# All low-order remainders on VectorE, the residual as a product with the identity

**Profile.** How to read it: one execution, slowest core, us unless ns; L and a number is a source line. 1 busy time by engine, 2 the same in 40 slices (tenths; PEclk the granted TensorE clock), 3 DMA queues, 4 the chain that set the end, 5 groups by cost and what they waited for, 6 DMA issues and landing times.

```text
span 122.8 us, 1472 instructions; the slowest of 8 cores (116.1 to 122.8 us)
## 1 busy us (share of the span) xinstructions
PE 95.6 (78%) x507; PEld 71.8 (58%) x507; DVE 94.2 (77%) x127; ACT 66.9 (55%) x113; POOL 55.0 (45%) x36
## 2 busy tenths in 40 slices
PE   6489988999659822999946999999506999999800
PEld 6386756776337502687724787789405767865500
DVE  0024968899669998999999999997997579788160
ACT  4044749584198994019980799968026468320020
POOL 1000000069203699912569382999970089900010
PEclk9999999999999995589999999999975599999997
DMA  2989999999999999997970997940000000000004
GB/s 54 248 266 312 314 350 340 352 331 328 328 350 354 348 344 330 287 307 268 292 250 25 256 290 295 418 196 0 0 0 0 0 0 0 5 0 0 0 4 146
DMA packets 7446, 24.52 MB, mean 200 GB/s; under 512 B 976, under 2 KB 1456, under 8 KB 7440
## 3 DMA queue, kind: packets, MB, share of 16 engines
q1 hardware_dynamic: 7168, 24.14, 60.5%
q10 hardware_dynamic: 272, 0.30, 0.9%
HBM read 23.97 MB, written 0.46 MB: 199 GB/s over the span
## 4 chain that ended last, share of the span: by engine, by line
DVE 21%; DMA 20%; PE 19%; issue 15%; POOL 13%; ACT 7%; POOLq 0%; DVEq 0%; ACTq 0%
DMA w_raw<-w_all 15%; PE bank L298 6%; POOL w_raw L1046 6%; DVE ln L850 5%; DMA ident<-identity 5%; ACT w_hi L592 4%; DVE k_mix L772 4%; DVE w_lo L751 3%; POOL w_lo L1027 3%; PE bank L308 2%; PE bank L490 2%; PE bank L315 2%; DVE prob L796 2%; POOL b_lo L1027 2%; PE bank L375 2%
## 5 line engine op out<-in xcount | busy, mean ns | idle before, releaser
L1027 POOL TENSOR_TENSOR w_lo<-w_raw,w_hi 128x1024 fp32r<-128x1024 f32 x14 | 37.4, 2684 | 52.5 <-ACT w_hi L592 52.5
L592 ACT ACTIVATE w_hi<-w_raw 128x1024 fp32r<-128x1024 f32 x40 | 41.6, 1055 | 13.4 <-DMA w_raw<-w_all 10.2
L751 DVE TENSOR_TENSOR w_lo<-w_raw,w_hi 128x1024 fp32r<-128x1024 f32 x26 | 33.2, 1297 | 5.6 <-ACT w_hi L592 5.5
L298 PE MATMUL bank<-w_hi,xz_hi 128*112 128x512 f32 x48 | 20.5, 427 | 3.3 <-ACT w_hi L592 3.3
L298 PE MATMUL bank<-w_hi,xz_lo 128*112 128x512 f32 x48 | 19.9, 414 | 0.0
L308 PE MATMUL bank<-w_lo,xz_hi 128*112 128x512 f32 x48 | 15.2, 419 | 0.5 <-POOL w_lo L1027 0.3
L298 PEld LDWEIGHTS bank<-w_hi,xz_hi 128*112 128x112 f32 x48 | 9.0, 187 | 7.8 <-issue 5.3
L298 PEld LDWEIGHTS bank<-w_hi,xz_lo 128*112 128x112 f32 x48 | 9.0, 187 | 2.5
L610 ACT ACTIVATE prob<-prob,shift 112x112 f32<-112x112 f32 x16 | 6.0, 377 | 6.9 <-DVE shift L789 6.9
L308 PEld LDWEIGHTS bank<-w_lo,xz_hi 128*112 128x112 f32 x48 | 7.8, 180 | 3.0 <-POOL w_lo L1027 1.1
L751 DVE TENSOR_TENSOR xz_lo<-bank,xz_hi 128x448 fp32r<-128x448 f32 x4 | 2.5, 620 | 7.5 <-ACT xz_hi L592 7.5
(11 more groups left out here) (120 smaller groups left out, 188.2 us busy)
## 6 DMA issues: line engine op xcount, KB each, us to landing
w_raw<-w_all SPq DMA_DIRECT2D x40, 512.0 KB, 14.5
ct<-ctx_tok SPq DMA_DIRECT2D x3, 512.0 KB, 19.5
b_raw<-lora_b_bias SPq DMA_DIRECT2D x1, 512.0 KB, 8.0
x_in_sb<-x_tok SPq DMA_DIRECT2D x1, 448.0 KB, 5.5
a_raw<-lora_a SPq DMA_DIRECT2D x1, 256.0 KB, 7.5
out<-y SPq DMA_DIRECT2D x2, 112.0 KB, 2.5
out<-y ACTq DMA_DIRECT2D x1, 224.0 KB, 2.5
tables<-rotary_causal SPq DMA_DIRECT2D x1, 112.0 KB, 14.7
```

The lines of the kernel that those rows point to most:

```text
L298: pe.matmul(ACC[g][0:S, :], a[:, k, :], w_hi[c % RING][:, kk, :], start=(k == 0 and a is hi), stop=False)
L592: return act.activation(to, frm, ACT.Copy)
L751: return dve.tensor_tensor(to, a, b.bitcast(F32), ALU.subtract)
L1027: return pool.tensor_tensor(to, a, b.bitcast(F32), ALU.subtract)
```

**Starting point.**

| | before |
|---|---|
| time, median of 3 runs | 123.11 us (122.35 to 123.33) |
| span of the profiled execution, slowest core | 122.8 us |
| spans of the eight cores | 116.1 to 122.8 us |
| TensorE busy | 95.6 us, 78% |
| VectorE busy | 94.2 us, 77%, 127 instructions |
| ScalarE busy | 66.9 us, 55% |
| GpSimd busy | 55.0 us, 45%, 36 instructions |
| granted TensorE clock, 90 to 100 us | 0.66 |

**Task.**

```python
# per core: x (112, 1024), ctx (375, 1024)
x = layernorm(x + attention(x))        # 16 heads, rotary, causal, Wq Wk Wv Wo 1024x1024
a = x @ ctx.T
x = layernorm(x + softmax(a) @ ctx)    # cross attention without projections
y = x @ weight.T + bias                # 1024x1024
y = y + where(use_lora, (x @ A.T) @ Bw.T, 0)   # rank 16, adapter chosen by batch element
x = layernorm(x + y)
```

**Change tried.** VectorE makes all 40 weight remainders, all three of ct and those of a_raw and b_raw. GpSimd keeps three memsets and the three powers. The identity is no longer added to the last matrix: two products of the identity with a half of z2 open the two accumulations of the last stage. ScalarE rounds chunks 32 to 39 in another order and b_raw later; VectorE's order is laid out anew.

```diff
-HI_A = [0, 1, ..., 31, 34, 33, 32, 35, 37, 36, 38, 39]
-REST_V = [0, 1, 2, 3, 4, 5, 6, 7, 8, 10, 12, 13, 14, 15, 17, 23, 27, 28, 29, 31, 34, 35, 36, 37, 38, 39]
-REST_P = [9, 11, 16, 18, 19, 20, 21, 22, 24, 25, 26, 30, 33, 32]
+HI_A = list(range(CHUNKS))
+REST_V = list(range(CHUNKS))
...
# TensorE
-            pe.wait_ge(ct_rest_p, 2)
+            pe.wait_ge(ct_rest_v, 2)
...
-                                 start=(k == 0 and a is hz_hi and w is w_hi), stop=...)
+                return pe.matmul(..., start=False, stop=...)
+            def add_residual(n):
+                pe.wait_ge(z_set, 3 + n)
+                pe.wait_ge(cp_rest, 2)
+                pe.matmul(ACC[8 + n][0:S, :], ident[0:S, 0:S], z2[:, half(n)], start=True, stop=False)
...
+            add_residual(0)
             for k in range(GROUP):
                 pe.wait_ge(z_rounded, 3 + k // KK)
                 ffn(0, k, hz_hi, w_hi)
             turn_z(3, z2)
+            add_residual(1)
...
# ScalarE
-            round_w(34, 33)
+            round_w(32, 33)
+            round_z(1, xz_hi)
             round_a()
-            round_z(1, xz_hi)
-            round_b()
...
-            round_w(32, 35)
+            round_w(34, 35)
             round_z2(0)
             round_z2(1)
-            round_w(37)
+            round_w(36)
             round_z(3, hz_hi)
-            round_w(36, 38, 39)
+            round_b()
+            round_w(37, 38, 39)
...
# VectorE, between 39 us and 90 us: rest_w(16), (18) to (22), (24) to (26), (30) and rest_ct(0) go in between
# VectorE, from the end of the first norm on
             rest_z(1, xz_hi, xz_lo)
             set_back(0)
-            choose()
+            rest_ct(1)
             cross_top(0)
-            rest_w(34)
+            rest_ct(2)
+            rest_w(32)
             cross_top(1)
             rest_cp(0)
             cross_below()
             cross_invert()
             rest_cp(1)
+            rest_w(33)
             add_mix(0, 0)
             add_mix(1, 0)
             add_mix(0, 1)
             add_mix(1, 1)
             rest_z(2, hz_hi, hz_lo)
+            rest_z(3, hz_hi, hz_lo)
+            rest_w(34)
             stat(1, z2, 0)
             stat(1, z2, 1)
-            rest_z(3, hz_hi, hz_lo)
+            measure(1)
             rest_w(35)
-            measure(1)
+            choose()
+            rest_low(0)
+            keep_deviation()
+            rest_low(1)
             rest_w(36)
-            keep_deviation()
-            rest_w(37, 38)
             keep_low()
-            rest_w(39)
+            rest_w(37, 38, 39)
...
# GpSimd
-            rest_w(9, 11, 16, 18, 19, 20, 21, 22, 24, 25, 26, 30)
-            add_diag(32)
-            add_diag(33)
-            rest_ct(0)
             power(0)
-            rest_ct(1)
-            rest_w(33)
-            rest_low(0)
-            rest_w(32)
-            add_diag(38)
-            rest_low(1)
-            add_diag(39)
             power(1)
             power(2)
```

More of the change, by code:

```diff
@@ L52 @@
 TOP = 229344
-HI_A = [0, 1, 2, 3, 4, 5, 6, 7, 8, 9, 10, 11, 12, 13, 14, 15, 16, 17, 18, 19, 20, 21, 22, 23, 24, 25, 26, 27,
-        28, 29, 30, 31, 34, 33, 32, 35, 37, 36, 38, 39]
-HI_V = []
-REST_V = [0, 1, 2, 3, 4, 5, 6, 7, 8, 10, 12, 13, 14, 15, 17, 23, 27, 28, 29, 31, 34, 35, 36, 37, 38, 39]
-REST_P = [9, 11, 16, 18, 19, 20, 21, 22, 24, 25, 26, 30, 33, 32]
[L63 to L67, removed]
+HI_A = list(range(CHUNKS))
+REST_V = list(range(CHUNKS))
 def build(nc, x_tok, w_all, ctx_tok, lora_a, lora_b_bias, starts, route, rotary_causal, identity, out):
@@ L176, in build @@
         cweighed = sem("cweighed")
-        x_rest, w_rounded_v, w_rest_v = sem("x_rest"), sem("w_rounded_v"), sem("w_rest_v")
+        x_rest, w_rest_v = sem("x_rest"), sem("w_rest_v")
         qk_mixed, qk_rotated = sem("qk_mixed"), sem("qk_rotated")
@@ L190, in build @@
         warm_set, y_ready = sem("warm_set"), sem("y_ready")
-        pad_set, w_rest_p, diag_added = sem("pad_set"), sem("w_rest_p"), sem("diag_added")
-        ct_rest_p, low_rest, rstd_set = sem("ct_rest_p"), sem("low_rest"), sem("rstd_set")
+        pad_set, low_rest, rstd_set = sem("pad_set"), sem("low_rest"), sem("rstd_set")
         y_ready_a = sem("y_ready_a")
@@ L215, in wait_hi @@
         def wait_hi(engine, c):
[L217 to L220, removed]
+            engine.wait_ge(w_rounded_a, HI_A.index(c) + 1)
         def wait_rest(engine, c):
[L224 to L227, removed]
+            engine.wait_ge(w_rest_v, REST_V.index(c) + 1)
         def wait_consumed(engine, c):
@@ L240, in wait_whole @@
         def wait_whole(engine, c):
[L242 to L245, removed]
+            wait_raw(engine, c)
             if c >= RING:
@@ L523, in _ @@
             pe.wait_ge(cp_rounded, CC)
-            pe.wait_ge(ct_rest_v, 1)
+            pe.wait_ge(ct_rest_v, CC)
             mix(1, 0, (2,), hi_terms)
@@ L540, in ffn @@
                     wait_rest(pe, c)
-                return pe.matmul(ACC[8 + n][0:S, :], a[:, k, :], w[c % RING][:, kk, :],
-                                 start=(k == 0 and a is hz_hi and w is w_hi), stop=(n == 1 and k == KT - 1 and w is w_lo))
+                return pe.matmul(ACC[8 + n][0:S, :], a[:, k, :], w[c % RING][:, kk, :], start=False, stop=(n == 1 and k == KT - 1 and w is w_lo))
+            def add_residual(n):
+                pe.wait_ge(z_set, 3 + n)
+                pe.wait_ge(cp_rest, 2)
+                pe.matmul(ACC[8 + n][0:S, :], ident[0:S, 0:S], z2[:, half(n)], start=True, stop=False)
             def low_rank():
@@ L757, in rest_w @@
                              w_hi[c % RING][:, :, :]).then_inc(w_rest_v, 1)
[L759 to L762, removed]
             def mix_qk(g):
@@ L865, in rest_ct, with rest_low @@
                 subtract(ct_lo[c][:, :], ct[c][:, :], ct_hi[c][:, :]).then_inc(ct_rest_v, 1)
+            def rest_low(which):
+                dve.wait_ge(low_rounded, which + 1)
+                lo, raw, hi = ((a_lo[:, :, :], a_raw[:, :, :], a_hi[:, :, :]),
+                               (b_lo[0:RB, :], b_raw[0:RB, :], b_hi[0:RB, :]))[which]
+                subtract(lo, raw, hi).then_inc(low_rest, 1)
             def cross_top(p):
@@ L951, in _ @@
             rotate_qk(1)
-            rest_w(10)
+            rest_w(9, 10)
             mask_and_top(0)
             mask_and_top(1)
-            rest_w(12, 13)
+            rest_w(11, 12, 13)
             normalise(0)
@@ L958, in _ @@
             mix_qk(2)
-            rest_w(17)
+            rest_w(16)
             mix_qk(3)
@@ L962, in _ @@
             rotate_qk(3)
-            centre_ct(0)
+            rest_w(17, 18)
             mask_and_top(2)
@@ L966, in _ @@
             mask_and_top(3)
+            rest_w(19)
+            centre_ct(0)
             keep_prob_t(0)
             normalise(2)
+            rest_w(20)
+            normalise(3)
             centre_ct(1)
-            normalise(3)
-            rest_w(23)
+            rest_w(21, 22, 23)
             rest_cf(0)
@@ L974, in _ @@
             keep_prob_t(1)
+            rest_w(24)
             centre_ct(2)
@@ L977, in _ @@
             rest_heads(1)
-            rest_w(27, 28, 29)
+            rest_w(25, 26, 27, 28)
             add_attention(0)
@@ L982, in _ @@
             rest_z(0, xz_hi, xz_lo)
-            rest_w(31)
-            rest_ct(2)
+            rest_w(29, 30, 31)
+            rest_ct(0)
             add_attention(1)
@@ L1025, in _ @@
         def _(pool):
[L1026 to L1052, removed]
             def power(i):
@@ L1061, in _ @@
             pool.wait_ge(pad_set, 3)
-            pool.wait_ge(ident_in, 16)
-            rest_w(9, 11, 16, 18, 19, 20, 21, 22, 24, 25, 26, 30)
-            add_diag(32)
-            add_diag(33)
-            rest_ct(0)
-            power(0)
-            rest_ct(1)
-            rest_w(33)
-            rest_low(0)
-            rest_w(32)
-            add_diag(38)
-            rest_low(1)
-            add_diag(39)
+            power(0)
             power(1)
```

**After the run.** The edit cost 6.3% of the run time.

| | before | after |
|---|---|---|
| time, median of 4 runs | 123.22 us (122.35 to 123.40) | 131.00 us (130.43 to 132.97) |
| ratio after to before | | 1.063, 95% interval 1.055 to 1.071 |
| spans of the eight cores | 116.1 to 122.8 us | 126.0 to 128.6 us |
| VectorE busy, slowest core | 94.2 us | 93.9 us |
| GpSimd busy, slowest core | 55.0 us | 3.0 us |

The ratio leaves out the run of 132.97 us, in which one core lagged behind the others, and in the profile of the kernel with a's and b's remainders back on GpSimd cores 0 to 3 lagged behind cores 4 to 7.

A forecast was written before the change was run, and what follows sets the result against it. The prediction took the path to run through VectorE, over 90% busy in most slices from 20 to 105 us, and waits GpSimd causes in it. Sum: 123.1 - 4.5 + 7.9 = 126.5 us; predicted 126, between 120.8 and 129.5.

The forecast's parts named there:

- the gain up to z2: From the start until z2 is whole: a gain of about 4.5 us.
- the half clock behind the wait for b's remainder: TensorE in the tail, after standing still for b's remainder: the stall may bring half clock back, costing 1 us.
- VectorE's own stretching goes away: VectorE operations stretched beside GpSimd: they add up to 18 us, against about 21 us of remainders given to VectorE.
- Up to z1 the two cancel: Up to 84 us: stretching saves some 12 us, eleven remainders or so cost 13, so these cancel.
- Behind z1 the gain: Column shrinks from 5.85 to 0.2 us, z2 about 4 us earlier; TensorE's gap shrinks, half clock may go, another 1 to 2.
- The low-rank product waits for b's remainder: Tail: nearly 9 us of VectorE work ahead of the low-rank product, so TensorE stands still for some 4.
- Chunk 37's remainder behind t's costs 1.5 us: Tail: chunk 37's remainder stands behind t's on VectorE, another 1.5 us.
- The residual products hide in the stall: Tail, TensorE: the two residual products, 0.86 us each, hide in the stall.
- The strongest way to the other side: Without stretching VectorE runs ahead from 40 us, z2 comes 8 us earlier, the tail loses 6: 121 us.

**Why the direction was right and the size too small.**

The kernel became 6.3% slower (131.00 against 123.22 us) because VectorE, alone with all remainders, hands two of them late to the last stage: b's, which the low-rank product (x @ A.T) waits for, and that of weight chunk 37. TensorE stands still for them and then runs at half clock. From z2 whole to TensorE's last product (the tail) it takes 25.3 us instead of 14.7 on the median core. With only those two repaired (a's and b's remainders back on GpSimd, chunks 37 and 38 ahead of the remainder of t, the low-rank result) and the rest of the change kept, the kernel took 121.79 us, 1.4% less than the kernel before (interval 0.7 to 2.1%). I had forecast 126 us with a range to 129.5, so the time fell outside. Two terms were off by some 2 us each: the gain up to z2, forecast at 4.5 us, was 2.2, and the half clock behind the wait for b's remainder, forecast at 1 us, cost 3.1.

**VectorE's own stretching goes away: right.** The prediction took it that VectorE gets about as much time back as it is given. Busy time went from 94.2 to 93.9 us with 14 more weight remainders. The k_mix pair fell from 5.07 to 0.76 us and the column of the first norm from 5.85 to 0.16. The Trainium skill, SBUF — State Buffer, section "SBUF: two separate sides", describes one port pair that VectorE and GpSimd share as "an **exclusive lock**, not a bandwidth split", taken by a VectorE operation with two SBUF inputs against a GpSimd one that reads SBUF. The traces agree in which operations stretch: k_mix and the normalising product have two SBUF inputs, and the mask, with one input in PSUM, stays at 0.62 us in both. They agree in the length too. In the kernel before, the column of the first norm started at 85.33 us and ended at 91.18, when the last of three GpSimd subtractions in a row ended (91.16):

```profile
85.28 2.37 POOL L1027 TENSOR_TENSOR ct_lo<-ct,ct_hi 128x1024 fp32r<-128x1024 f32 x1
...
89.91 1.25 POOL L1027 TENSOR_TENSOR a_lo<-a_raw,a_hi 128x512 fp32r<-128x512 f32 x1
```

The centring of ct, with one SBUF input, stretched too (1.91 us beside GpSimd, 0.75 after); the page also names operations in a two-port mode, and no run here shows in which mode it ran. VectorE's weight remainders, with two SBUF inputs as well, hardly stretched (median 1.22 us in both). Where they met GpSimd's, GpSimd's took longer: in the kernel before, 56 of its 112 weight remainders on the eight cores overlapped one of VectorE's and took 2.85 us at the median, the others 2.40. So on VectorE it is the small operations that paid.

**Up to z1 the two cancel: wrong on seven cores of eight.** The prediction took it that up to the first norm shorter operations save what the added remainders cost. I read it from the profiled core, the slowest, where z1 was whole at 83.0 us; there it came 1.4 us earlier (81.6). That execution was a long one: in the four runs after the change the time is 1.8 to 1.9 us above the longest span, so by this estimate it took some 124.6 us, above every timed run of the kernel before (at most 123.4). The median core had z1 at 77.9 us and has it at 81.9: +4.1 us. k_mix ends 5.7 us earlier (45.6 to 39.9), but by the first remainder of the context tiles the lead is 1.6 us. From there to z1 VectorE has four weight remainders more, 1.14 us apart, and then itself waits for TensorE ahead of z1's first sum, by 2.5 us at the median (1.05 to 3.88), where no core waited before. Just before, TensorE had stood still for the remainder of chunk 25, until 67.6 to 71.1 us, for 2.7 us on seven cores and 1.1 us on the eighth. On six cores the clock fell to half in or behind that wait, and there VectorE waited 2.4 to 3.9 us for z1's first sum; on the other two, 1.05 and 1.06. That is the same chain as in the tail: a late remainder, a standstill, half clock. On core 1, TensorE's group from the page of the kernel after, with its idle time, and VectorE's wait:

```profile
L288 PE MATMUL bank<-w_lo,hz_hi 128*112 128x512 f32 x16 | 5.2, 418 | 3.5 <-DVE w_lo L738 3.5
...
76.21 0.69 DVE L837 TENSOR_TENSOR z<-bank,x_in_sb 112x512 f32<-112x512 f32 x1 [2.63 <-PE bank L288]
```

No run tested this wait by itself.

Behind z1 the gain came as forecast, and somewhat more: z1 to z2 fell by 5.9 us, the gap of 5.59 us and the half clock behind it are gone (granted clock 1.00 from 76 to 96 us on core 1). Together z2 comes 2.2 us earlier on the median core, and not the 4.5 of the forecast. With the early weight remainders back on GpSimd the median z1 came at 76.9 us.

**The low-rank product waits for b's remainder: right.** I counted nearly 9 us of VectorE's work ahead of it and a stall of some 4. It was 9.11 us on every core (3.30 before), the stall 4.38.

**Half clock behind the stall costs 1 us: the step of the tail that failed.** It costs two to three. On core 1 TensorE ran from 106.3 to 112.4 us at a granted clock of 0.50, its weight products 0.43 us apart instead of 0.24: half of 6.1 us, 3.1, is lost. With the stall filled by products that compute nothing and chunk 37 in time, the part behind the low-rank product's start took 11.48 us, against 13.7 with chunk 37 in time and no filling: 2.25 us. The kernel before had shown the price: behind its gap of 5.59 us the granted clock was 0.50 from 92 to 96 us on the profiled core, and from 84 to 92 us on core 5. The Trainium skill, TensorE: Matmul & The Clock Gate, section "Part 1: The HAM clock gate", has the gate at either 1.2 or 2.4 GHz, by how busy TensorE has lately been; the two distances and the granted clocks of 0.50 and 1.00 agree with these two levels.

**Chunk 37's remainder behind t's costs 1.5 us: right as a wait, too small as a price.** The wait was 1.57 us. It can also bring half clock: in the changed kernel two of eight cores lost clock a second time, with tails of 27.5 us. Moving chunks 37 and 38 alone took 2.4 us off the median tail and 3.2 us off the time (131.0 to 127.8).

**The residual products hide in the stall: half right.** The prediction put the two products of the identity with z2 at nothing, as hidden in the stall. The second stands right ahead of the stall. The first (0.86 us for the two calls into which it is split) stands ahead of the transposes of z2's second half, which start 0.77 us after z2 is whole, against 0.38 before. VectorE, which now has the remainder of that half ahead of the statistics, idles 1.40 us until it is transposed and rounded, and the whole queue to b's remainder shifts. Were b's remainder in time, TensorE could start the low-rank product about 4.6 us after z2 is whole (an estimate from the start of its last product ahead of the stall), against 3.3 before. That difference of 1.3 us includes the residual; it wasn't measured by itself.

The sum with the measured terms: 123.2 us, less 2.2 up to z2, plus 5.8 to the low-rank product, 3.1 of half clock and 1.6 of waiting for chunk 37, gives 131.5; 131.0 was measured. The strongest way to the other side, VectorE running ahead so that z2 comes 8 us earlier, didn't come: its lead of 5.7 us at k_mix was gone by z1.

**What to carry to other kernels.**

Where one engine takes over all of a kind of work, count its queue from each event on the path to the first result that another engine waits for, and put that result first: here the places of two remainders decided between 6% slower and 1.4% faster. One repair changed only the order on VectorE (chunks 37 and 38); the other moved a's and b's remainders to another engine, and whether putting them first in VectorE's own queue does as much was not run. Price every new wait of TensorE with the half clock behind it, from a gap of the same trace, and look for the next wait too: here the clock fell there once the first was gone. Where the metric is the slowest core, take the marks on all cores before a term is read from one.

**What the runs showed that I had not expected.**

A wait of only 1.57 us, with TensorE at work before and after it, could bring half clock. It came late: on core 3 of the kernel with a's and b's remainders back on GpSimd, TensorE resumed at 109.12 us, ran three products at full speed, and slowed only behind 109.8. Behind the same wait, different cores of one run lost 0, 1.5 or 3.0 us. With the wait gone (chunks 37 and 38 moved as well), no core lost clock there, and the part behind the low-rank product's start took 11.48 us on all eight. What decides between the three values stays open.

Filling the wait for b's remainder with 20 products that compute nothing kept the clock through it (1.00 from 98 to 116 us with chunks 37 and 38 moved as well), but took nothing off the tail (25.4 us) as long as the second wait stood behind.

GpSimd's operations stretch beside VectorE as well: in the kernel after, the power of the second norm took 1.47 us beside a weight remainder, and that of the first norm, without one beside it, 0.55:

```profile
85.79 0.55 POOL L1025 TENSOR_TENSOR ln<-ln,minus_half 112x1 f32<-112x1 f32 x1 [84.83 <-DVE ln L826]
102.56 1.47 POOL L1025 TENSOR_TENSOR ln<-ln,minus_half 112x1 f32<-112x1 f32 x1 [16.22 <-DVE ln L826]
```
